# Writing y's high f16 halves by casting DMAs on GpSimd's queue in a two-layer graph attention kernel

## The chip, the cores and the metric

One Trainium2 chip, all eight of its cores. Each core computes 512 of the 4096 rows of the output and reads all keys and values. The metric is the device time of the slowest core in microseconds: 151.99 us, the median of two runs (151.87 to 152.11). In what follows PE is TensorE, DVE is VectorE, ACT is ScalarE, POOL is GpSimd and SP is SyncE, which only issues DMAs here.

## What is computed

```python
# x, y: 4096 x 128, adj: 4096 x 4096 of 0 and 1
h = relu(layernorm(x))
n = norm(h, axis=-1)
A = tanh(h @ h.T / (n @ n.T) * b / 8) * 8
A = exp(A) * adj
A = A / sum(A, axis=-1)
x = x + (A @ h) @ W.T + bias                  # layer 1
h = relu(layernorm(x))
cos = l2norm(h) @ l2norm(y).T
P = softmax(cos where adj is 1, else -1e7)
x = x + 0.5 * (P @ y) + 0.5 * h               # layer 2
```

## The kernel before

Keys come in 32 tiles of 128, in eight groups of four tiles. A step takes two or four tiles of keys against all or half of a core's 512 queries, always 1024 columns: PE makes scores in PSUM, ACT applies tanh and exp (layer 1) or exp (layer 2), DVE multiplies by the adjacency (`mask`, L687) and makes the low half of the weights (`low`, L694), PE multiplies weights by values. There are 32 steps, 16 of each layer.

To keep float32's accuracy at f16's speed, most operands are split in a high f16 part and a low one that holds the rest; scores and products are then sums of three matmuls. In the code layer 1's tensors have the index 0 and layer 2's the index 1. For layer 2 the keys are `yT` (the columns of y, in `keys[1]`) and the values are `y` (in `vals[1]`, where a tile takes 130 columns, 128 of them filled). SP loads a group of y in float32 to `rows` (L286) and of yT to `y_T` (L289, four slots). ACT makes the high halves by a copy with conversion: `split_yT(g)` (L478) after the load of yT, `split_yv(g)` (L482) after that of y. POOL makes the low halves by subtraction: `low_yT(g)` (L888) and `low_yv(g)` (L897), each after ACT's part of the group.

Layer 1's keys are normalized on the way: for each group of x, DVE makes mean and variance, POOL the reciprocal root `rstd_x(g)`, DVE normalizes with it (`norm_x(g)`, L605), ACT splits (`split_x(g)`, L448), DVE makes the low part (`low_x(g)`, L636) and the sum of squares (L629), POOL its reciprocal root `inv_x(g)`, and DVE makes of that the scale of the keys (`scale_x(g)`, L644). All of POOL's roots share one line, L869.

The order of work on each engine is written out by hand: tables (`SCALAR_AT`, `POOL_AT` and so on) give each piece of work of each group a beat, step i starts at beat 4 i, and each engine issues what is due beat by beat. Within a beat the order is that of the loops. Every engine runs its queue in order and waits on semaphores.

Of the kernel before, what the change touches and what calls it, by code (L numbers as in the profile page):

```python
# [25 lines left out]
ACT = mybir.ActivationFunctionType  # L26
# [31 lines left out]
    copy_keys=[None, -10, 4, 16, 20, 26, 26, 32],  # L58
    exps=[2, 4, 12, 15, 17, 21, 24, 29, 32, 36, 42, 45, 49, 55, 59, 62, None, None, None, None, None, None, None,
        None, None, None, None, None, None, None, None, None],  # L60
    split_yT=[20, 27, 44, 49, 62, 83, 85, 87],
    split_yv=[28, 40, 46, 63, 73, 79, 87, 108],
    square_y=[None, None, None, None, 61, 79, 99, None],
    copy_att=[54, 64],
    copy_att_T=[55, 64],
# [30 lines left out]
)  # L96

POOL_AT = dict(
    rstd_x=[-39, -38, -36, -24, -7, -7, -6, 4],
    inv_x=[-40, -11, -8, -7, -5, 2, 11, 11],  # L100
    bias_x=[7],
# [12 lines left out]
def two_layers(nc, x_keys, x_own, y_keys, yT, adjT, WT, bias, b, out):  # L114
# [43 lines left out]
    with ExitStack() as ctx:  # L158
# [57 lines left out]
        y_in = [one(f"y_in{g}") for g in range(NG)]  # L216
        yT_in = [one(f"yT_in{g}") for g in range(NG)]
        adj_in = [one(f"adj_in{g}") for g in range(NG)]
        (x_in_rest, const_in, w_in, res_in, twos_ready, ident_ready, x_bias,
         x_stats, x_mv, x_var, x_rstd, x_shift, x_h, x_h_act, x_hi, x_lo, x_ss, x_inv, x_scale, x_turned, x_keys_ready,  # L220
         q0_len, q0_f, q0_hi, q0_turned, q0_ready, q0_lo, x_z, values_ready, half_done,
         y_hi, yT_hi, y_ss, y_ss_max, y_lo, yT_lo, y_scale,
         scores_ready, scores_free, exp_ready, wts_ready, lo_ready, products_done,
         att_ready, sum_ready, att_turned, att_T_ready, proj_ready, x1_ready, s1_stats, s1_mv, s1_var,
         s1_rstd, c1_ready, s1_ss, s1_ss_max, s1_len, q1_f, q1_hi, q1_lo, q1_turned,
# [1 line left out]
            x_in_rest const_in w_in res_in twos_ready ident_ready x_bias  # L227
            x_stats x_mv x_var x_rstd x_shift x_h x_h_act x_hi x_lo x_ss x_inv x_scale x_turned x_keys_ready
            q0_len q0_f q0_hi q0_turned q0_ready q0_lo x_z values_ready half_done
            y_hi yT_hi y_ss y_ss_max y_lo yT_lo y_scale  # L230
            scores_ready scores_free exp_ready wts_ready lo_ready products_done
            att_ready sum_ready att_turned att_T_ready proj_ready x1_ready s1_stats s1_mv s1_var
            s1_rstd c1_ready s1_ss s1_ss_max s1_len q1_f q1_hi q1_lo q1_turned
# [60 lines left out]
        def _(pe):  # L294
# [49 lines left out]
            def scores(i):  # L344
                layer, t0, n, u0, un = steps[i]
                g = t0 // GT
                if i >= 2:
                    pe.wait_ge(scores_free, i - 1)
                if layer == 0:
                    pe.wait_ge(x_keys_ready, g + 1)  # L350
                    pe.wait_ge(q0_ready, 1)
                    if g >= NF:
                        pe.wait_ge(q0_hi, 1)
                        pe.wait_ge(q0_lo, 1)
                else:
                    pe.wait_ge(yT_hi, g + 1)
                    pe.wait_ge(yT_lo, g + 1)
                    pe.wait_ge(q1_hi, 1 if u0 + un <= HALF else 2)
                    pe.wait_ge(q1_lo, 1 if u0 + un <= HALF else 2)
                w = un * P  # L360
                if layer == 0 and g < NF:
                    for j in range(n):
                        t = t0 + j - g * GT
                        last = nc.tensor.matmul(S[i % 2][:, j * w:(j + 1) * w], keys32[:, g, t * P:(t + 1) * P],  # L364
                                                q32_T[:, u0 * P:u0 * P + w], start=True, stop=True)
                    last.then_inc(scores_ready, 1)
                    return
                q = q_T[layer][:, :, u0 * P:u0 * P + w]
                for j in range(n):
                    t = t0 + j - (NF * GT if layer == 0 else 0)  # L370
                    k = keys[layer][:, :, t * P:(t + 1) * P]
                    o = S[i % 2][:, j * w:(j + 1) * w]
                    nc.tensor.matmul(o, k[:, 0, :], q[:, 0, :], start=True, stop=False)  # L373
                    nc.tensor.matmul(o, k[:, 0, :], q[:, 1, :], start=False, stop=False)  # L374
                    last = nc.tensor.matmul(o, k[:, 1, :], q[:, 0, :], start=False, stop=True)  # L375
                last.then_inc(scores_ready, 1)

            def products(i):
                layer, t0, n, u0, un = steps[i]
                pe.wait_ge(*low_done(i))  # L380
                if i == 0:
                    pe.wait_ge(values_ready, 1)
                if layer == 1:
                    if is32(i):
                        pe.wait_ge(y_in[t0 // GT], 16)
                    else:
                        pe.wait_ge(y_hi, t0 // GT + 1)
                        pe.wait_ge(y_lo, t0 // GT + 1)
                w = un * P
                hi = wts[i % SLOTS][:, :].bitcast(BF16).rearrange("p (c two) -> p two c", two=2)[:, 1, :]  # L390
                lo = wts_lo[i % SLOTS]
                for u in range(u0, u0 + un):
                    h = u // HALF
                    first, final = i == first_of[layer, h], i == last_of[layer, h]
                    if first and layer == 1 and u % HALF == 0:
                        pe.wait_ge(att_ready, h + 1)
                    o = sums(h)[:, u % HALF, :]
                    for j in range(n):
                        c = slice(j * w + (u - u0) * P, j * w + (u - u0 + 1) * P)
                        if is32(i):  # L400
                            last = nc.tensor.matmul(o, wts[i % SLOTS][:, c], rows[:, t0 + j, 0:D + 1],  # L401
                                                    start=first and j == 0 and u % HALF == 0,
                                                    stop=final and j == n - 1, skip_group_check=True)
                            continue
                        v = vals[layer][:, :, t0 + j - (NF * GT if layer == 0 else 0), :]
                        nc.tensor.matmul(o, hi[:, c], v[:, 0, 0:D + 1], start=first and j == 0 and u % HALF == 0,  # L406
                                         stop=False, skip_group_check=True)
                        nc.tensor.matmul(o[:, 0:D], hi[:, c], v[:, 1, 0:D], start=False, stop=False,  # L408
                                         skip_group_check=True)
                        last = nc.tensor.matmul(o, lo[:, c], v[:, 0, 0:D + 1], start=False,  # L410
                                                stop=final and j == n - 1, skip_group_check=True)
                    if i == NS - 1 and u == HALF - 1:
                        last.then_inc(half_done, 1)
                last.then_inc(products_done, 1)
# [20 lines left out]
        def _(act):  # L435
# [37 lines left out]
                act.wait_ge(q0_turned, 1)  # L473
                nc.scalar.activation(q_T[0][:, 0, :], T[1][:, :], ACT.Copy).then_inc(q0_hi, 1)

            def split_yT(g):
                act.wait_ge(yT_in[g], 16)
                nc.scalar.activation(keys[1][:, 0, cols(g)], y_T[:, g % YSLOTS, :], ACT.Copy).then_inc(yT_hi, 1)  # L478

            def split_yv(g):  # L480
                act.wait_ge(y_in[g], 16)
                nc.scalar.activation(vals[1][:, 0, group(g), 0:D], rows[:, group(g), 0:D], ACT.Copy).then_inc(y_hi, 1)  # L482

            def square_y(g):
                act.wait_ge(y_in[g], 16)
                act.wait_ge(y_ss, g)
# [54 lines left out]
            for beat in BEATS:  # L541
# [13 lines left out]
                    copy_keys(g)  # L555
                for i in due(SCALAR_AT["exps"], beat):
                    exps(i)
                for g in due(SCALAR_AT["split_yT"], beat):
                    split_yT(g)
                for g in due(SCALAR_AT["split_yv"], beat):  # L560
                    split_yv(g)
                for g in due(SCALAR_AT["square_y"], beat):
                    square_y(g)
                for h in due(SCALAR_AT["copy_att"], beat):
# [288 lines left out]
        def _(pool):  # L853
# [25 lines left out]
            def bias_x():  # L879
# [3 lines left out]
                    last = nc.gpsimd.tensor_tensor(x_res[:, u, :], x_res[:, u, :], bias_row[:, :], ALU.add)  # L883
                last.then_inc(x_bias, 1)

            def low_yT(g):
                pool.wait_ge(yT_hi, g + 1)
                nc.gpsimd.tensor_tensor(keys[1][:, 1, cols(g)], y_T[:, g % YSLOTS, :], keys[1][:, 0, cols(g)],  # L888
                                        ALU.subtract).then_inc(yT_lo, 1)

# [2 lines left out]
                inverse_root(key_scale[1][:, group(g)], ss[1][:, group(g)], y_scale)  # L893

            def low_yv(g):
                pool.wait_ge(y_hi, g + 1)
                nc.gpsimd.tensor_tensor(vals[1][:, 1, group(g), 0:D], rows[:, group(g), 0:D],  # L897
                                        vals[1][:, 0, group(g), 0:D], ALU.subtract).then_inc(y_lo, 1)

# [8 lines left out]
            for beat in BEATS:  # L908
                for g in due(POOL_AT["rstd_x"], beat):
                    rstd_x(g)  # L910
                for g in due(POOL_AT["inv_x"], beat):
                    inv_x(g)
                for _ in due(POOL_AT["bias_x"], beat):
                    bias_x()
                for g in due(POOL_AT["low_yT"], beat):
                    low_yT(g)
                for g in due(POOL_AT["inv_y"], beat):
                    inv_y(g)
                for g in due(POOL_AT["low_yv"], beat):
                    low_yv(g)  # L920
                for h in due(POOL_AT["len_1"], beat):
                    len_1(h)
                for h in due(POOL_AT["rstd_1"], beat):
                    rstd_1(h)
# [30 lines left out]
```

## Time and profile before

| | us |
|---|---|
| median of the runs | 151.99 (151.87 to 152.11) |
| the profiled execution, its own time | 151.97 |
| its span (core 2, the slowest of eight) | 150.3 |
| spans of the eight cores | 145.1 to 150.3 |
| DVE busy | 121.1 (81%) |
| PE busy | 113.4 (75%) |
| ACT busy | 90.1 (60%) |
| POOL busy | 69.8 (46%) |

The profile shows one execution on core 2. A time in a row counts from the span's start. In a timeline a row is: start, duration, engine and line, operation, what is written from what, how many, and in brackets the idle time of the engine before it with what ended that idle time. SPq is SP's queue, where a DMA's issue is shown and not its transfer.

### The profile page before, as it was taken

To read this page: it belongs to the slowest core of one execution; us is meant where nothing else is said; L and a number is where in the kernel's file an instruction comes from. 1 tells how busy PE (TensorE), PEld (TensorE's weight loads), DVE (VectorE), ACT (ScalarE), POOL (GpSimd) and SP (SyncE) were. 2 spreads that over 40 slices of the span, in tenths; PEclk is the share of its full clock that TensorE was granted. 3 is DMA by queue.
4 is the path that set the end of the run, shared out by engine and by line. 5 is a ranking of instruction groups with operands and counts; after the bars stand their busy time and mean duration, and the time that the engine had idled before them with its cause. 6 is when DMAs were issued, how large, how long until landed. Compare 5 with 4: busy or idle time off the path is not lost.

```text
span 150.3 us, 3471 instructions; the slowest of 8 cores (145.1 to 150.3 us)
## 1 busy us (share of the span) xinstructions
PE 113.4 (75%) x1060; PEld 92.4 (61%) x1060; DVE 121.1 (81%) x335; ACT 90.1 (60%) x190; POOL 69.8 (46%) x61
## 2 busy tenths in 40 slices
PE   0230699199993599999298359999999999956991
PEld 0110444057891399998287259888999886635691
DVE  0764934999986998999994986657999999999943
ACT  0055279089939995999907732576996954603300
POOL 3070207093699421389900197415399705925000
PEclk9999999999999569999969956999999999997799
DMA  3399989972989700797300002000000000000001
GB/s 95 95 315 262 335 223 344 333 249 94 137 253 169 258 31 2 188 301 164 119 4 2 0 0 70 4 0 2 4 0 4 2 0 0 4 0 0 4 0 70
DMA packets 11649, 15.55 MB, mean 103 GB/s; under 512 B 752, under 2 KB 9456, under 8 KB 10608
## 3 DMA queue, kind: packets, MB, share of 16 engines
q1 hardware_dynamic: 11072, 14.95, 34.4%
q10 hardware_dynamic: 560, 0.39, 0.8%
q8 instruction: 9, 0.15, 0.4%
q14 instruction: 8, 0.07, 0.1%
HBM read 15.07 MB, written 0.26 MB: 102 GB/s over the span
## 4 chain that ended last, share of the span: by engine, by line
DVE 26%; PE 22%; issue 17%; DMA 16%; ACT 8%; SPq 5%; POOL 3%; DVEq 1%; ACTq 0%; POOLq 0%
DMA rows<-x_keys 11%; DVE wts L687 9%; DVE wts_lo L694 6%; DMA y_T<-yT 5%; PE O L401 4%; ACT wts L519 3%; ACT wts L505 3%; PE O L406 3%; PE S L373 3%; PE O L410 3%; PE S L374 3%; PE O L408 3%; PE S L375 2%; SPq L261 2%; POOL q_len L869 2%
## 5 line engine op out<-in xcount | busy, mean ns | idle before, releaser
L687 DVE TENSOR_TENSOR wts<-adj,wts 128x1024 f32<-128x1024 f32 x32 | 41.7, 1307 | 1.6 <-ACT wts L512 0.8
L406 PE MATMUL O<-vals,wts 128*128 128x129 f16 x176 | 33.4, 230 | 8.8 <-DVE wts_lo L694 8.5
L512 ACT ACTIVATE wts<-S,key_scale 128x256 f32<-128x256 f32 (+1 forms) x52 | 23.2, 530 | 20.3 <-PE S L375 14.5
L410 PE MATMUL O<-vals,wts_lo 128*128 128x129 f16 x176 | 33.7, 230 | 0.0
L408 PE MATMUL O<-vals,wts 128*128 128x128 f16 x176 | 33.6, 228 | 0.0
L373 PE MATMUL S<-q_T,keys 128*128 128x256 f16 (+1 forms) x92 | 28.0, 305 | 2.6 <-ACT keys L456 2.6
L694 DVE TENSOR_TENSOR wts_lo<-wts 128x1024 f16<-128x1024 f32 x22 | 29.3, 1334 | 0.8
L374 PE MATMUL S<-q_T,keys 128*128 128x256 f16 (+1 forms) x92 | 28.0, 304 | 0.0
L375 PE MATMUL S<-q_T,keys 128*128 128x256 f16 (+1 forms) x92 | 27.8, 302 | 0.0
L505 ACT ACTIVATE wts<-S,key_scale 128x256 f32<-128x256 f32 (+1 forms) x52 | 23.2, 529 | 5.7 <-DVE key_scale L644 3.9
L406 PEld LDWEIGHTS O<-vals,wts 128*128 128x128 bf16 x176 | 18.0, 102 | 11.3 <-issue 11.0
L401 PE MATMUL O<-rows,wts 128*128 128x129 f32 x160 | 21.1, 287 | 3.1 <-DVE wts L687 3.1
L401 PEld LDWEIGHTS O<-rows,wts 128*128 128x128 f32 x160 | 19.9, 202 | 4.2 <-issue 4.0
L869 POOL TENSOR_TENSOR key_scale<-sq_len,neg_half 128x4 f32<-128x4 f32 x8 | 13.5, 1691 | 18.7 <-DVE sq_len L674 18.7
L519 ACT ACTIVATE wts<-wts,shift_col 128x1024 f32<-128x1024 f32 x16 | 18.4, 1153 | 0.5
L408 PEld LDWEIGHTS O<-vals,wts 128*128 128x128 bf16 x176 | 18.2, 103 | 0.5
L869 POOL TENSOR_TENSOR rstd<-var_eps,neg_half 128x4 f32<-128x4 f32 x8 | 9.2, 1152 | 19.2 <-DVE var_eps L594 19.2
L410 PEld LDWEIGHTS O<-vals,wts_lo 128*128 128x128 f16 x176 | 17.9, 102 | 0.0
L583 DVE BATCH_NORM_STATS2 stats_x<-rows 128x6 f32<-128x128 f32 x32 | 7.0, 280 | 12.1 <-DMA rows<-x_keys 11.9
L888 POOL TENSOR_TENSOR keys<-y_T,keys 128x512 f16<-128x512 f32 x8 | 15.1, 1889 | 3.6 <-ACT keys L478 3.6
L869 POOL TENSOR_TENSOR inv<-sq_len,neg_half 128x4 f32<-128x4 f32 x8 | 12.0, 1508 | 7.4 <-DVE squares L629 7.4
L364 PE MATMUL S<-q_T,keys 128*128 128x512 f32 x24 | 13.2, 695 | 0.0
(78 smaller groups left out, 161.8 us busy)
## 6 DMA issues: line engine op xcount, KB each, us to landing
adj<-adjT SPq DMA_DIRECT2D x8, 1024.0 KB, 13.8
rows<-y_keys SPq DMA_DIRECT2D x8, 256.0 KB, 4.0
y_T<-yT SPq DMA_DIRECT2D x8, 256.0 KB, 4.2
rows<-x_keys SPq DMA_DIRECT2D x7, 256.0 KB, 13.2
x_res<-x_own SPq DMA_DIRECT2D x1, 256.0 KB, 11.3
out<-x_res ACTq DMA_DIRECT2D x2, 128.0 KB, 1.7
rows<-x_keys SPq DMA_DIRECT2D x1, 128.0 KB, 3.1
rows<-x_keys ACTq DMA_DIRECT2D x1, 128.0 KB, 3.4
```

The costliest lines, as they stand in the source:

```text
L373: nc.tensor.matmul(o, k[:, 0, :], q[:, 0, :], start=True, stop=False)
L374: nc.tensor.matmul(o, k[:, 0, :], q[:, 1, :], start=False, stop=False)
L375: last = nc.tensor.matmul(o, k[:, 1, :], q[:, 0, :], start=False, stop=True)
L401: last = nc.tensor.matmul(o, wts[i % SLOTS][:, c], rows[:, t0 + j, 0:D + 1], start=first and j == 0 and u % HALF == 0, stop=final and j == ...
L406: nc.tensor.matmul(o, hi[:, c], v[:, 0, 0:D + 1], start=first and j == 0 and u % HALF == 0, stop=False, skip_group_check=True)
L408: nc.tensor.matmul(o[:, 0:D], hi[:, c], v[:, 1, 0:D], start=False, stop=False, skip_group_check=True)
L410: last = nc.tensor.matmul(o, lo[:, c], v[:, 0, 0:D + 1], start=False, stop=final and j == n - 1, skip_group_check=True)
L505: last = nc.scalar.activation(e[:, c], S[i % 2][:, c], ACT.Tanh, scale=key_scale[0][:, t0 + j:t0 + j + 1])
L512: last = nc.scalar.activation(e[:, c], S[i % 2][:, c], ACT.Exp, scale=key_scale[1][:, t0 + j:t0 + j + 1])
L687: nc.vector.tensor_tensor(w, adj[:, t0:t0 + n, u0 * P:(u0 + un) * P], w, ALU.mult).then_inc(wts_ready, 1)
L694: nc.vector.tensor_tensor(wts_lo[i % SLOTS][:, :], w, hi, ALU.subtract).then_inc(lo_ready, 1)
L869: nc.gpsimd.tensor_tensor(out_, in_, neg_half[:, 0:in_.shape[1]], ALU.pow).then_inc(ready, 1)
```

## The change

ACT's two functions and their rows in its table go. On POOL two functions come that start DMAs from the inputs in DRAM (float32) straight to the f16 tiles `keys[1]` and `vals[1]`, with a semaphore for each group; the conversion takes place in the transfer. SP's loads of y and yT in float32 stay, since the low halves and the norms need them. The low halves' functions now wait for SP's load and for the casting DMA. PE waits for the casting DMAs' semaphores in place of ACT's.

```diff
 SCALAR_AT = dict(
-    split_yT=[20, 27, 44, 49, 62, 83, 85, 87],
-    split_yv=[28, 40, 46, 63, 73, 79, 87, 108],
...
 POOL_AT = dict(
+    cast_yT=[-5, -5, 0, 0, 8, 8, 13, 13],
+    cast_yv=[-5, -5, 0, 0, 8, 8, 13, 13],
...
-                    pe.wait_ge(yT_hi, g + 1)
+                    pe.wait_ge(yT_hi[g], 16)
...
-                        pe.wait_ge(y_hi, t0 // GT + 1)
+                        pe.wait_ge(y_hi[t0 // GT], 16)
...
-            def split_yT(g):
-                act.wait_ge(yT_in[g], 16)
-                nc.scalar.activation(keys[1][:, 0, cols(g)], y_T[:, g % YSLOTS, :], ACT.Copy).then_inc(yT_hi, 1)
-
-            def split_yv(g):
-                act.wait_ge(y_in[g], 16)
-                nc.scalar.activation(vals[1][:, 0, group(g), 0:D], rows[:, group(g), 0:D], ACT.Copy).then_inc(y_hi, 1)
...
+            def cast_yT(g):
+                pool.dma_start(keys[1][:, 0, cols(g)], yT[:, cols(g)]).then_inc(yT_hi[g], 16)
+
+            def cast_yv(g):
+                pool.dma_start(vals[1][:, 0, group(g), 0:D], y_keys[:, group(g), :]).then_inc(y_hi[g], 16)
+
             def low_yT(g):
-                pool.wait_ge(yT_hi, g + 1)
+                pool.wait_ge(yT_in[g], 16)
+                pool.wait_ge(yT_hi[g], 16)
...
             def low_yv(g):
-                pool.wait_ge(y_hi, g + 1)
+                pool.wait_ge(y_in[g], 16)
+                pool.wait_ge(y_hi[g], 16)
...
+                for g in due(POOL_AT["cast_yT"], beat):
+                    cast_yT(g)
+                for g in due(POOL_AT["cast_yv"], beat):
+                    cast_yv(g)
```

Where the new issues stand on POOL is best seen in its order. Before, around step 0 to 3 of layer 1 (L869 is a root: inv of groups 3, 4 and 5, rstd of groups 6 and 7; L888 is low_yT(0); L883 is bias_x):

```order
L869 TENSOR_TENSOR inv<-sq_len0,neg_half 128x4
L869 TENSOR_TENSOR rstd<-var_eps,neg_half 128x4
L869 TENSOR_TENSOR inv<-sq_len0,neg_half 128x4 x2
L869 TENSOR_TENSOR rstd<-var_eps,neg_half 128x4
L888 TENSOR_TENSOR keys1<-y_T,keys1 128x512
L883 TENSOR_TENSOR x_res<-x_res,bias_row 128x128 x4
L869 TENSOR_TENSOR inv<-sq_len0,neg_half 128x4 x2
```

The same stretch of POOL in the changed kernel, whose lines have moved: L859 is the root, L877 the cast of yT, L880 the cast of y, L885 low_yT(0), L873 bias_x.

```order
L859 TENSOR_TENSOR inv<-sq_len0,neg_half 128x4
L859 TENSOR_TENSOR rstd<-var_eps,neg_half 128x4
L859 TENSOR_TENSOR inv<-sq_len0,neg_half 128x4
L877 DMA keys1<-yT 128x512 x2
L880 DMA vals1<-y_keys 128x4x128 x2
L877 DMA keys1<-yT 128x512 x2
L880 DMA vals1<-y_keys 128x4x128 x2
L859 TENSOR_TENSOR inv<-sq_len0,neg_half 128x4
L859 TENSOR_TENSOR rstd<-var_eps,neg_half 128x4
L885 TENSOR_TENSOR keys1<-y_T,keys1 128x512
L873 TENSOR_TENSOR x_res<-x_res,bias_row 128x128 x4
L877 DMA keys1<-yT 128x512 x2
```

The pair inv of groups 4 and 5 is taken apart, and eight issues stand between them, ahead of rstd of group 7. Behind bias_x come four issues more, and only then inv of groups 6 and 7, which in the list of before come right behind bias_x.

On ACT, before, the same stretch of time (L456 copies transposed keys of layer 1 from PSUM, L478 is split_yT(0), L519 the exp of a step, L448 split_x(6)):

```order
L456 ACTIVATE keys0<-T0 128x2x512
L478 ACTIVATE keys1<-y_T 128x512
L519 ACTIVATE wts0<-wts0,shift_col 128x1024
L448 ACTIVATE vals0<-rows 128x4x128
L505 ACTIVATE wts1<-S0,key_scale0 128x256 x4
```

And in the changed kernel, where L458 copies the keys, L513 is the exp and L450 is split_x(6):

```order
L458 ACTIVATE keys0<-T0 128x2x512
L513 ACTIVATE wts0<-wts0,shift_col 128x1024
L450 ACTIVATE vals0<-rows 128x4x128
L499 ACTIVATE wts1<-S0,key_scale0 128x256 x4
```

Only the copy from y_T has gone; the rest keeps its order, here and in the 15 other places.

## Rows read from the trace of the kernel before

**Rows 1.** Busy us, share of the span and instructions of each engine, from the page.

```profile
PE 113.4 (75%) x1060; PEld 92.4 (61%) x1060; DVE 121.1 (81%) x335; ACT 90.1 (60%) x190; POOL 69.8 (46%) x61
```

**Rows 2.** Table by stretches, core 2; the first row names its columns.

```profile
core 2: us, PE busy (x) PEld busy (x) DVE busy (x) ACT busy (x) POOL busy (x), PEclk, DMA share, GB/s
42.30:47.20 4.90, 3.34 (x35) 2.94 (x33) 3.07 (x10) 2.99 (x6) 4.61 (x4) 1.00 0.80 255
47.20:79.00 31.80, 26.34 (x278) 23.73 (x278) 30.63 (x79) 26.35 (x49) 16.73 (x13) 0.85 0.49 133
```

**Rows 3.** The chain that ended last, 26 to 62 us: start, us, what.

```profile
37.12 7.00 DMA y_T<-yT
```

**Rows 4.** Timeline of ACT, 40 to 52 us.

```profile
40.88 1.05 ACT L456 ACTIVATE keys<-T 128x1024 f16<-128x1024 f16 x1
44.21 0.63 ACT L478 ACTIVATE keys<-y_T 128x512 f16<-128x512 f32 x1 [2.27 <-DMA y_T<-yT]
44.74 1.13 ACT L519 ACTIVATE wts<-wts,shift_col 128x1024 f32<-128x1024 f32 x1
45.78 0.61 ACT L448 ACTIVATE vals<-rows 128x512 f16<-128x512 f32 x1
```

**Rows 5.** Timeline of DVE, 42 to 66 us.

```profile
43.46 1.21 DVE L687 TENSOR_TENSOR wts<-adj,wts 128x1024 f32<-128x1024 f32 x1
46.50 0.72 DVE L636 SCALAR_TENSOR_TENSOR vals<-rows,vals 128x512 f16<-128x512 f32 x1 [1.83 <-ACT vals L448]
47.14 1.72 DVE L605 TENSOR_SCALAR rows<-rows,mv,rstd 128x128 f32<-128x128 f32 x4
48.77 1.21 DVE L687 TENSOR_TENSOR wts<-adj,wts 128x1024 f32<-128x1024 f32 x1
...
54.70 0.29 DVE L667 SCALAR_TENSOR_TENSOR squares_y<-rows 128x128 f32<-128x128 f32 x1
...
56.69 0.22 DVE L644 TENSOR_SCALAR key_scale<-inv,b_col 128x4 f32<-128x4 f32 x1
...
60.22 1.23 DVE L687 TENSOR_TENSOR wts<-adj,wts 128x1024 f32<-128x1024 f32 x1 [0.77 <-ACT wts L519]
```

**Rows 6.** Timeline of POOL, 31 to 54 us.

```profile
32.00 3.04 POOL L869 TENSOR_TENSOR inv<-sq_len,neg_half 128x4 f32<-128x4 f32 x1
38.84 1.01 POOL L869 TENSOR_TENSOR rstd<-var_eps,neg_half 128x4 f32<-128x4 f32 x1 [3.80 <-DVE var_eps L594]
39.82 3.45 POOL L869 TENSOR_TENSOR inv<-sq_len,neg_half 128x4 f32<-128x4 f32 x2
43.55 1.98 POOL L869 TENSOR_TENSOR rstd<-var_eps,neg_half 128x4 f32<-128x4 f32 x1 [0.29 <-DVE var_eps L594]
45.52 1.15 POOL L888 TENSOR_TENSOR keys<-y_T,keys 128x512 f16<-128x512 f32 x1
46.63 2.14 POOL L883 TENSOR_TENSOR x_res<-x_res,bias_row 128x128 f32<-128x128 f32 x4
```

**Rows 7.** Timeline of DVE on core 0, norm_x(7).

```profile
43.46 2.34 DVE L605 TENSOR_SCALAR rows<-rows,mv,rstd 128x128 f32<-128x128 f32 x4 [0.97 <-POOL rstd L869]
```

**Rows 8.** Groups by line, ACT: busy us, mean ns, idle before.

```profile
L482 ACT ACTIVATE vals<-rows 128x512 f16<-128x512 f32 x8 | 5.1, 643 | 0.0
L478 ACT ACTIVATE keys<-y_T 128x512 f16<-128x512 f32 x8 | 5.0, 645 | 2.3 <-DMA y_T<-yT 2.3
```

**Rows 9.** SP's issues of y and yT: ns min/median/max.

```profile
L286 SPq DMA_DIRECT2D rows<-y_keys x8: 378/378/963, 36.7 to 69.8; - x8
L289 SPq DMA_DIRECT2D y_T<-yT x8: 327/473/507, 37.1 to 89.8; - x8
```

**Rows 10.** Groups by line, POOL.

```profile
L888 POOL TENSOR_TENSOR keys<-y_T,keys 128x512 f16<-128x512 f32 x8 | 15.1, 1889 | 3.6 <-ACT keys L478 3.6
L897 POOL TENSOR_TENSOR vals<-rows,vals 128x512 f16<-128x512 f32 x8 | 12.5, 1571 | 1.1 <-ACT vals L482 1.1
```

**Rows 11.** Timeline of SP's queue: the load of y's group 1.

```profile
44.01 0.38 SPq L286 DMA_DIRECT2D rows<-y_keys  x1
```

More of the change, by code:

```diff
@@ L218, in two_layers @@
         adj_in = [one(f"adj_in{g}") for g in range(NG)]
+        yT_hi = [one(f"yT_hi{g}") for g in range(NG)]
+        y_hi = [one(f"y_hi{g}") for g in range(NG)]
         (x_in_rest, const_in, w_in, res_in, twos_ready, ident_ready, x_bias,
@@ L221, in two_layers @@
          q0_len, q0_f, q0_hi, q0_turned, q0_ready, q0_lo, x_z, values_ready, half_done,
-         y_hi, yT_hi, y_ss, y_ss_max, y_lo, yT_lo, y_scale,
+         y_ss, y_ss_max, y_lo, yT_lo, y_scale,
          scores_ready, scores_free, exp_ready, wts_ready, lo_ready, products_done,
@@ L229, in two_layers @@
             q0_len q0_f q0_hi q0_turned q0_ready q0_lo x_z values_ready half_done
-            y_hi yT_hi y_ss y_ss_max y_lo yT_lo y_scale
+            y_ss y_ss_max y_lo yT_lo y_scale
             scores_ready scores_free exp_ready wts_ready lo_ready products_done
@@ L557, in _ @@
                     exps(i)
[L558 to L561, printed above, removed]
                 for g in due(SCALAR_AT["square_y"], beat):
```

## The prediction

> **What bounds the kernel now.** I read the engines' shares first. DVE is busy 121.1 of 150.3 us, ACT 90.1 and POOL 69.8 [rows 1]. The change takes work from ACT and gives issues to POOL, so neither share decides; what decides is who waits for these two, and where. The table by stage answers the first half: from 47.2 to 79.0 us DVE is busy 30.63 of 31.80 us [rows 2]. A delay of DVE at the head of that stretch has no gap to vanish in. What follows it is the hand-over between the layers and then layer 2, a chain that starts from the products of that stretch, so such a delay reaches the end in full.
>
> The head of that stretch is where the chain that ended last runs over the change. It goes through the load y_T<-yT, 7.00 us long [rows 3], into ACT, which finishes L456 at 41.93 (40.88 + 1.05), waits 2.27 us for that load and only then runs L478, split_yT(0), at 44.21 [rows 4]. Behind it stands L448, split_x(6), at 45.78; DVE waits 1.83 us for it, runs L636 at 46.50 and at 47.14 L605, norm_x(7) [rows 5]. That looks like several us to win. But L605 has a second condition: the reciprocal root rstd of group 7 on POOL. In program order POOL does inv_x(4) and inv_x(5) (one row: 39.82, 3.45 us, ending 43.27), then rstd_x(7) from 43.55 to 45.53 [rows 6]. So without any y_T in the way L605 could have started at about 45.6, not earlier: 1.5 us is all that can be won there. On core 0 that second wait is already the one that ends last: its L605 waits 0.97 us for POOL's rstd [rows 7].
>
> **What the change removes.** Sixteen ACT instructions, 8 x 645 ns and 8 x 643 ns, 10.3 us [rows 8]. In 47.2 to 79.0 ACT is busy 26.35 of 31.80 us and DVE almost always [rows 2]; DVE waits for ACT there once, 0.77 us at 60.22 [rows 5]. I count those 0.77 us as won. The rest of the 10.3 us is time in which ACT was not waited for: price zero, and the cover is DVE's own queue, which is full. The wait for y_T of 2.27 us goes too, but what comes of it is bounded by rstd as above.
>
> **What the change adds.** Sixteen DMA issues on POOL. Eight of them (two yT, two y, two yT, two y) stand between inv_x(4) and inv_x(5), four after bias_x and ahead of inv_x(6) and inv_x(7), four behind inv_y(0), as the two lists of POOL show. They wait for nothing, so POOL runs into them at once, and POOL's queue is in order: rstd_x(7) now stands behind eight issues. Call their time X. Before, the inv pair ended at 43.27; now 43.27 + X. rstd_x(7) itself took 1.98 us beside a busy DVE; alone such an instruction takes 1.01 us [rows 6], and DVE now stands still, so rstd ends at about 44.3 + X and L605 starts at 44.4 + X in place of 47.14. **The shift of DVE is X - 2.74 us**, and behind L605 on DVE stand the mask of step 5, squares and scales of groups 4 to 7 and every later mask: all of layer 1's rest.
>
> No row shows a DMA issued by POOL, so X is bounded. From below: SP's issues of the same two tensors, 378 and 473 ns in the median [rows 9]; eight at 378 ns are 3.0 us. From above: the costliest ordinary POOL work on a tile of this size, 1889 ns [rows 10]; eight are 15.1 us. Between them I take what POOL itself needs for small things, since these issues are GpSimd work and not SP's: 1.01 us for the 128x4 root [rows 6] for each yT cast, whose piece is one run per partition, and 1571 ns, the mean of L897 [rows 10], for each y cast, which is written in four separate runs per partition (vals has 130 columns per tile, of which 128 are filled). Four of each: X = 4 x 1.01 + 4 x 1.57 = 10.3 us.
>
> The Trainium skill, DMA: Bandwidth & Descriptors, Specifications, gives the GpSimd path about 1 us to the first byte and SP's and ACT's path 0.6 us. By that figure as an estimate X would be 8 us and the time 156.5 us; SP's rows here [rows 9] are issue times and not first bytes, and no row so far shows POOL's.
>
> The four casts of groups 4 and 5 cost 2 x 1.01 + 2 x 1.57 = 5.2 us on POOL ahead of inv_x(6). Behind rstd's end that makes 1.15 (low_yT) + 2.14 (bias) [rows 6] + 5.2 + 1.0 = 9.5 us to the end of inv_x(6). DVE wants it for L644 at 56.69, which is 9.55 us after L605 [rows 5]. It just fits: price zero, but at 1.89 us a cast it is 7.6 in place of 5.2 and DVE waits about 2.3 us more. The last four casts lie before work that is wanted only in layer 2.
>
> The transfers: the first eight casts read 2.1 MB more, in a stretch where DMA was busy 0.80 of the time at 255 GB/s [rows 2]. What they can delay there is adjacency of groups 6 and 7 and y of group 1. The first of these that anyone reads is y of group 1, issued at 44.01 [rows 11] and read by DVE's L667 at 54.70 [rows 5], and DVE itself is shifted later. Price zero as long as POOL does not wait for the transfers.
>
> The waits of low_yT and low_yv for y_in and yT_in were there before through ACT. Their price is zero; what POOL makes there is wanted only in layer 2.
>
> **The sum**, against the profiled execution's own time of 151.97 us (span 150.3 and 1.7 around it; the median of the runs, 151.99, is the same): 151.97 + 10.3 - 2.74 - 0.77 = **158.8 us**. For other X: 151.5 at 3.0, 155.0 at 6.6, and at 15.1 with the 2.3 us of the second wait 165.9.
>
> **Rivals.** *Issues as cheap as SP's* (X from 3.0 to 6.6 us): DVE is shifted by 0.3 to 3.9 us and gets 0.77 back, 151.5 to 155.0 us: no difference, or none to speak of. For it: SP's rows. Against it: POOL's work on a 128x512 tile takes 1.15 us at its fastest, low_yT at 45.52 [rows 6]. It decides below 0.8 us a cast.
>
> *POOL is not held at all* (not slower): the issues pass to the DMA side and inv_x(5) starts at once. Then L605 starts at 45.6, 1.5 us earlier, and with 0.77 us at 60.22 the time is 149.7 us, or some tenths less where ACT's free time helps once more. It decides if X is under 2.7 us. Against it: on SP an issue holds the queue for 0.38 us and more.
>
> *POOL waits for the transfers*: if an issue lasts until there is room for its transfer, the eight last as long as what moves meanwhile: 2.1 MB of casts, 1.0 MB of adjacency, 0.5 MB of y, 3.7 MB at 255 GB/s [rows 2], 14.4 us, so 162.9 us. For it: y_T's 7.00 us in that crowd, where SP's issue was long over [rows 3].
>
> *DVE starves the issues*: POOL work beside a busy DVE took 1.98, 2.45 (3.45 less 1.0) and 3.04 us where it takes 1.01 alone [rows 6]. If casts suffer alike, the first one loses some 1.4 us until DVE stands still, and the four casts ahead of inv_x(6), beside a busy DVE, lose 1.0 to 1.4 us each, which DVE then waits for: 158.8 + 1.4 + 4.8 = 165.0 us. The Trainium skill, SBUF — State Buffer, Who interferes with whom, has this as a rule: a DVE instruction in a two-port mode locks GpSimd out and a GpSimd-issued DMA waits for its descriptors; by that page a tensor_tensor takes only the read side, so masks would not do it and tensor_scalar would. What row 39.82 shows is POOL's arithmetic slowed beside both kinds; no row shows descriptors.
>
> **How the numbers follow.** Chances: forecast (X from 6.6 to 15.1) 0.58; transfers 0.08; starved 0.08; cheap issues 0.18; POOL not held 0.08. Slower by over 2% (above 155.0) is the first three, 0.74. Within 2%, about what a measurement of this kernel can tell from no change, are the cheap issues and half of the last, 0.22. Faster is the other half of the last, 0.04. The range, 151.5 to 167 us, leaves out the last case and the tail above the starved one.
>
> **What would show it.** In the changed profile: eight DMA issues on POOL from about 42.3 us, their sum X, near 10 us; rstd of group 7 behind them; DVE waiting for it ahead of L605, from about 45.4 (the mask of step 4 and L636 behind it) to 54.7, some 9 us, where this core waited for ACT 1.83 us and core 0 for POOL 0.97, and DVE full again behind it; ACT 10 us less busy, without L478 and L482 and without the wait for y_T. DVE's busy time stays near 121 us. I am wrong if the sum X is under 6.6 us, if POOL lists the issues but inv_x(5) starts beside them, or if DVE's delay is made up before 79 us plus shift. A second wait of DVE, for POOL's inv at scale_x(6), would say that the casts cost more than 1.3 us each.

## The result, and the profile after

The changed kernel takes 156.9 us (median of 11 runs, 154.95 to 158.43) against 151.35 us for the kernel before (10 runs, 149.68 to 152.84): a ratio of **1.0353, 95% interval 1.0287 to 1.0419**, slower by about 5.5 us. A second comparison of the same two kernels gave 1.0371 (1.0301 to 1.0441). The profiled execution of the changed kernel took 155.27 us, span 153.7.

The page's shares, the answer to [rows 1], and its DMA queues:

```profile
PE 113.1 (74%) x1060; PEld 91.9 (60%) x1060; DVE 123.3 (80%) x335; ACT 82.7 (54%) x174; POOL 77.0 (50%) x77
...
q1 hardware_dynamic: 11072, 14.95, 34.1%
q0 software_dynamic: 5376, 2.10, 11.7%
...
keys<-yT POOLq DMA_DIRECT2D x8, 128.0 KB, 10.1
vals<-y_keys POOLq DMA_DIRECT2D x8, 128.0 KB, 11.9
```

ACT lost 7.4 us of work, POOL got 7.2 more, and DVE, which got nothing new to do, is busy 2.2 us longer. The sixteen casts land 10 to 12 us after their issue in the median.

Timeline of POOL, core 2, the answer to [rows 6]:

```profile
40.53 2.45 POOL L859 TENSOR_TENSOR inv<-sq_len,neg_half 128x4 f32<-128x4 f32 x1
42.94 1.29 POOL L877 DMA_DIRECT2D keys<-yT  x2
44.21 1.53 POOL L880 DMA_DIRECT2D vals<-y_keys  x2
45.70 1.12 POOL L877 DMA_DIRECT2D keys<-yT  x2
46.77 1.55 POOL L880 DMA_DIRECT2D vals<-y_keys  x2
48.27 1.09 POOL L859 TENSOR_TENSOR inv<-sq_len,neg_half 128x4 f32<-128x4 f32 x1
49.28 1.06 POOL L859 TENSOR_TENSOR rstd<-var_eps,neg_half 128x4 f32<-128x4 f32 x1
```

Eight issues hold POOL from 42.94 to 48.27: X = 5.33 us, about 0.6 us for a cast of yT and 0.76 for one of y. Timeline of DVE, core 2, the answer to [rows 5]:

```profile
44.17 1.22 DVE L677 TENSOR_TENSOR wts<-adj,wts 128x1024 f32<-128x1024 f32 x1
45.31 0.68 DVE L626 SCALAR_TENSOR_TENSOR vals<-rows,vals 128x512 f16<-128x512 f32 x1
50.45 2.32 DVE L595 TENSOR_SCALAR rows<-rows,mv,rstd 128x128 f32<-128x128 f32 x4 [4.46 <-POOL rstd L859]
52.69 1.49 DVE L677 TENSOR_TENSOR wts<-adj,wts 128x1024 f32<-128x1024 f32 x1
```

DVE's 1.83 us for ACT are gone, and 4.46 us for POOL's rstd stand in their place, on all eight cores within 0.01 us. How far the delay carries is read best from the starts of DVE's 32 masks, each less the start of mask 0 of its core, in the timelines (us, median of the eight cores; for L605, norm_x(7), likewise):

```
                  norm_x(7)  mask 5   mask 7  mask 14  mask 20  mask 31
before                17.86    20.1     28.4     53.5     79.1    112.5
after                 21.34    23.6     31.9     57.6     85.5    118.0
```

So 3.5 us are lost at norm_x(7), 0.6 more by mask 14, and 1.4 more by the last mask: 5.5 in all. These are the cores in the middle: the time is that of the slowest core, which can carry a wait of its own besides. The second and third piece are in no step of the prediction. (A median in us is over all executions of a kernel, a ratio over those in the faster of its two states; the profiles of the kernel before, of e1, e4 and e7 were taken in the slower one, and of the last three only rows of DVE and POOL are read.)

### The profile page after: what moved, and what is told of

Its sections match the earlier page's. It is cut to its first block, busy times and chain, and to the rows that moved or that the text cites. A ratio compares the mean times of both kernels' runs of the same rounds, so it can differ in the third digit from the quotient of the medians.

```text
span 153.7 us, 3471 instructions; the slowest of 8 cores (151.3 to 153.7 us)
## 1 busy us (share of the span) xinstructions
PE 113.1 (74%) x1060; PEld 91.9 (60%) x1060; DVE 123.3 (80%) x335; ACT 82.7 (54%) x174; POOL 77.0 (50%) x77
## 3 DMA queue, kind: packets, MB, share of 16 engines
q1 hardware_dynamic: 11072, 14.95, 34.1%
q0 software_dynamic: 5376, 2.10, 11.7%
HBM read 19.27 MB, written 0.26 MB: 127 GB/s over the span
## 4 chain that ended last, share of the span: by engine, by line
PE 33%; DVE 22%; DMA 18%; issue 12%; SPq 5%; POOL 5%; ACT 3%; DVEq 1%; ACTq 0%; POOLq 0%
DMA rows<-x_keys 11%; DVE wts L677 7%; PE O L403 6%; DVE wts_lo L684 4%; PE O L408 4%; DMA y_T<-yT 4%; PE O L412 4%; PE O L410 4%; PE S L375 4%; PE S L376 3%; PE S L377 3%; DVE squares_y L657 3%; SPq L263 2%; DMA rows<-y_keys 2%; POOL q_len L859 2%
## 5 line engine op out<-in xcount | busy, mean ns | idle before, releaser
L677 DVE TENSOR_TENSOR wts<-adj,wts 128x1024 f32<-128x1024 f32 x32 | 43.0, 1345 | 1.9 <-ACT wts L506 1.9
L408 PE MATMUL O<-vals,wts 128*128 128x129 f16 x176 | 32.7, 228 | 9.5 <-DVE wts_lo L684 9.5
L506 ACT ACTIVATE wts<-S,key_scale 128x256 f32<-128x256 f32 (+1 forms) x52 | 23.2, 524 | 24.4 <-PE S L377 18.9
L412 PE MATMUL O<-vals,wts_lo 128*128 128x129 f16 x176 | 32.8, 227 | 0.0
L410 PE MATMUL O<-vals,wts 128*128 128x128 f16 x176 | 32.7, 225 | 0.0
L375 PE MATMUL S<-q_T,keys 128*128 128x256 f16 (+1 forms) x92 | 27.6, 300 | 6.6 <-ACT wts L499 5.2
L376 PE MATMUL S<-q_T,keys 128*128 128x256 f16 (+1 forms) x92 | 27.6, 300 | 0.0
L377 PE MATMUL S<-q_T,keys 128*128 128x256 f16 (+1 forms) x92 | 27.6, 300 | 0.0
L403 PE MATMUL O<-rows,wts 128*128 128x129 f32 x160 | 21.3, 289 | 3.5 <-DVE wts L677 3.5
L859 POOL TENSOR_TENSOR key_scale<-sq_len,neg_half 128x4 f32<-128x4 f32 x8 | 13.5, 1690 | 20.2 <-DVE sq_len L664 20.2
L513 ACT ACTIVATE wts<-wts,shift_col 128x1024 f32<-128x1024 f32 x16 | 18.3, 1150 | 0.7
L859 POOL TENSOR_TENSOR rstd<-var_eps,neg_half 128x4 f32<-128x4 f32 x8 | 8.3, 1039 | 19.6 <-DVE var_eps L584 19.5
L859 POOL TENSOR_TENSOR inv<-sq_len,neg_half 128x4 f32<-128x4 f32 x8 | 12.7, 1614 | 5.3 <-DVE squares L619 5.3
L375 PEld LDWEIGHTS S<-q_T,keys 128*128 128x128 f16 x92 | 9.4, 102 | 8.8 <-issue 7.1
L366 PE MATMUL S<-q_T,keys 128*128 128x512 f32 x24 | 14.5, 750 | 0.0
```

Of the source, the lines that this page charges most:

```text
L506: last = nc.scalar.activation(e[:, c], S[i % 2][:, c], ACT.Exp, scale=key_scale[1][:, t0 + j:t0 + j + 1])
L677: nc.vector.tensor_tensor(w, adj[:, t0:t0 + n, u0 * P:(u0 + un) * P], w, ALU.mult).then_inc(wts_ready, 1)
L859: nc.gpsimd.tensor_tensor(out_, in_, neg_half[:, 0:in_.shape[1]], ALU.pow).then_inc(ready, 1)
```

## The experiments

Two theories to begin with. **P**: what counts is POOL's time at the place of the casts, since DVE waits for a root that stands behind them. **Q**: what counts is the transfers, 4.2 MB more read from HBM (15.07 to 19.27 MB) in the crowd of loads. A third, **R**, for the rest of the loss: POOL's low halves now run at other moments, where they hold DVE's operations of two inputs. Mask starts are medians as above, e1 to e12 are the runs.

```
                             mask 5  mask 7  mask 14  mask 20  mask 31    ratio to before (95%)
e2  POOL filler               23.9    32.2    56.6     82.1     115.5     1.0287 (1.0151 to 1.0422)
e1  casts behind rstd         18.9    31.0    56.7     84.6     117.1     1.0418 (1.0329 to 1.0507)
e5  and lows late             18.9    30.8    54.1     82.3     114.8     1.0182 (1.0075 to 1.0288)
e7  and low_yT(0) late        18.9    30.7    54.3     82.0     114.5     1.0031 (0.9993 to 1.0069)
e8  four casts ahead          20.4    30.4    54.0     81.6     114.0     1.0183 (1.0123 to 1.0242)
e3  lows late                 23.6    32.2    55.7     83.8     116.3     1.0295 (1.0210 to 1.0380)
a2  after, again              23.6    31.9    57.8     86.1     118.6     1.0371 (1.0301 to 1.0441)
e10 lows late, again          23.6    31.9    55.7     83.7     116.2     1.0194 (1.0138 to 1.0251)
e6  before, lows late         20.1    28.4    52.3     78.9     112.2     0.9952 (0.9910 to 0.9993)
e4  before, ACT twice         20.3    28.5    53.8     79.6     113.3     1.0011 (0.9967 to 1.0056)
e9  casts in idle time        19.4    27.5    53.0     81.0     113.5     1.0067 (1.0010 to 1.0125)
e12 and low_yT(5) late        19.4    27.5    53.0     79.8     113.1     1.0016 (0.9973 to 1.0060)
```

**POOL's time alone, without a transfer (e2).** In the kernel before:

```diff
+    fill=[0],
+                for k in range(5):
+                    nc.gpsimd.tensor_tensor(filler[:, k, :], filler[:, 5, :], neg_half[:, 0:4], ALU.pow)
```

> The kernel before, with five root operations of 128x4 into a scratch tile put on POOL at the place where the casts stand in the changed kernel, between inv_x(4) and inv_x(5); no cast, no transfer, ScalarE keeps its splits. At 1.0 to 1.1 us each they hold POOL about 5.3 us, as long as the eight casts did. Theory P: the wait of VectorE's L605 for rstd shows at about 4.5 us on all cores, and the time is that of before plus 3.4: 154 to 155.5 us. Theory Q: POOL's time there is covered, 151 to 152 us.

Timelines of POOL, core 2, and of DVE, core 4:

```profile
41.04 5.28 POOL L891 TENSOR_TENSOR filler<-filler,neg_half 128x4 f32<-128x4 f32 x5
46.29 1.00 POOL L872 TENSOR_TENSOR inv<-sq_len,neg_half 128x4 f32<-128x4 f32 x1
47.27 1.00 POOL L872 TENSOR_TENSOR rstd<-var_eps,neg_half 128x4 f32<-128x4 f32 x1
...
47.46 2.34 DVE L607 TENSOR_SCALAR rows<-rows,mv,rstd 128x128 f32<-128x128 f32 x4 [4.88 <-POOL rstd L872]
```

5.28 us of POOL give the same wait (1.95 to 4.88 us by core), mask 5 is 3.8 us late, and the time is 153.82 against 150.43 us, 3.4 us more. No byte was moved for it. P holds for the first piece, and Q isn't needed there.

**The casts behind the root (e1).**

```diff
-    cast_yT=[-5, -5, 0, 0, 8, 8, 13, 13],
-    cast_yv=[-5, -5, 0, 0, 8, 8, 13, 13],
+    cast_yT=[5, 5, 5, 5, 12, 12, 13, 13],
+    cast_yv=[5, 5, 5, 5, 12, 12, 13, 13],
```

> The changed kernel with its first eight casts issued behind the last layer-norm root of x (rstd_x(7)) instead of ahead of it, and the last eight behind inv_x(6) and inv_x(7); all sixteen casts and their bytes stay. Theory P (the place in POOL's order: VectorE's L595 waits while POOL issues the casts that stand ahead of the root): VectorE's wait of 4.46 us for rstd falls under 0.7 us, mask 5 starts at 20.1 to 20.4 us behind mask 0 as it did before the change (23.3 to 24.3 with it), and of the 5.5 us lost about 3.4 come back: 153 to 154 us, with the rest left in the bunch of low halves. Theory Q (the transfers themselves: 2 MB more that pass the queues while x and y are loaded): nothing comes back, 155.5 to 157.5 us.

The wait for rstd fell to 0.98 us and mask 5 starts at 18.9, earlier than in either kernel, but the time is 156.39 us: nothing came back. Core 7, POOL and then DVE, shows why:

```profile
48.80 3.00 POOL L880 DMA_DIRECT2D vals<-y_keys  x4
56.79 1.16 POOL L885 TENSOR_TENSOR keys<-y_T,keys 128x512 f16<-128x512 f32 x1 [4.99 <-DMA keys<-yT]
57.92 1.68 POOL L873 TENSOR_TENSOR x_res<-x_res,bias_row 128x128 f32<-128x128 f32 x4
59.57 2.02 POOL L859 TENSOR_TENSOR inv<-sq_len,neg_half 128x4 f32<-128x4 f32 x2
...
60.77 0.23 DVE L634 TENSOR_SCALAR key_scale<-inv,b_col 128x4 f32<-128x4 f32 x1 [5.22 <-POOL inv L859]
```

The wait moved: low_yT(0) now reaches the head of POOL's queue before its cast has landed, waits 4.99 us, and inv_x(6) stands behind it; DVE waits for that root 1.5 to 5.2 us on all cores. My expectation of 153 to 154 us missed this.

**Without that wait, and the dose (e5, e7, e8).** e5 is e1 with four low halves moved as in e3 below. e7 is e5 with low_yT(0) behind inv_x(6) and inv_x(7):

```diff
-    low_yT=[6, 19, 19, 22, 28, 35, 36, 41],
+    low_yT=[11, 19, 19, 22, 28, 35, 36, 41],
```

e8 is e7 with four of the casts ahead of the root again (cast_yv likewise):

```diff
-    cast_yT=[5, 5, 5, 5, 12, 12, 13, 13],
+    cast_yT=[-5, -5, 5, 5, 12, 12, 13, 13],
```

> Both moves together: casts behind rstd_x(7), and the four low halves behind inv_y(2). Theories P and R together: all 5.5 us come back, 150.5 to 151.8 us, about the kernel before, as ScalarE's 10.3 us were covered there but for 0.8 us. Theory Q: 155 us or more. If ScalarE's splits did cost more than that 0.8 us, it ends below 150 us.

> Casts behind rstd_x(7), the four low halves behind inv_y(2), and now also low_yT(0) behind inv_x(6) and inv_x(7): in the run without this last move POOL stood in low_yT(0) until its cast had landed, the two roots stood behind it, and VectorE waited for inv 1.5 to 5.7 us at mask 7. Theory P (only what stands behind a cast in POOL's order pays, for its issue or for its landing): that wait goes, mask 7 starts at 26.5 to 27 (30.8 without the move, 28.4 in the kernel before), and the time is 1 to 2 us below the kernel before: 148.5 to 150.5. Theory Q (the transfers pay): the time stays at 153 to 155.

> As the run before it, but with four of the casts (2.7 us of POOL) ahead of rstd_x(7) again, where the changed kernel has eight (5.3 us). Theory P, with a wait that follows the issue time one for one: VectorE's wait for rstd is 4.46 less 2.65, 1.8 us on all cores (1.0 with none ahead), mask 5 starts 0.8 us later than with none, and the time is 0.5 to 1 us above that run. Theory Q: no difference between them.

e5 is 1.8% above the kernel before, its four runs between 152.8 and 156.2 us, where the expectation was to be level with it: on six of the eight cores it kept the wait for inv of e1, 1.9 to 5.7 us. In e7 no wait for rstd over 1 us and none for inv is left, and at 152.56 against 151.72 us it can't be told from the kernel before. That speaks against Q, which expected 153 to 155 us for it, but it is not the 1 to 2 us below the kernel before that P expected either. Mask 7 did not come forward as expected (30.7, not 27): from mask 5 to mask 7 DVE took 12.0 us on core 4 where it takes 8.05 before, now by slow operations instead of a wait. Timeline of DVE in e7, core 4:

```profile
44.90 1.12 DVE L595 TENSOR_SCALAR rows<-rows,mv,rstd 128x128 f32<-128x128 f32 x4 [0.97 <-POOL rstd L859]
...
50.21 1.02 DVE L626 SCALAR_TENSOR_TENSOR vals<-rows,vals 128x512 f16<-128x512 f32 x1
51.16 1.47 DVE L677 TENSOR_TENSOR wts<-adj,wts 128x1024 f32<-128x1024 f32 x1
52.55 0.54 DVE L657 SCALAR_TENSOR_TENSOR squares_y<-rows 128x128 f32<-128x128 f32 x1
...
54.74 2.00 DVE L657 SCALAR_TENSOR_TENSOR squares_y<-rows 128x128 f32<-128x128 f32 x1
```

The last four of these took 0.68, 1.22, 0.28 and 0.29 us before; POOL's bias_x runs beside the first three (50.18 to 53.41) and its inv_x pair and low_yT(0) beside the last (53.37 to 56.59). e8 has the wait at 2.00 us on all cores, between 0.97 with no cast ahead and 4.46 with eight, as P wants; it expected 1.8. Its time, 2.0 us above e7, is more than the 0.5 to 1 us expected, and the median of its mask starts behind mask 7 is no later than e7's. In the profiled execution its two slowest cores, 0 and 5 (151.9 and 152.2 us; the others 146.2 to 149.0), wait for rows of y; core 0:

```profile
68.54 0.29 DVE L657 SCALAR_TENSOR_TENSOR squares_y<-rows 128x128 f32<-128x128 f32 x1 [3.00 <-DMA rows<-y_keys]
```

On core 5 it is 2.26 us, on the others 0.4 at the most. So late transfers account for this execution; that they do so in the other runs of e8 isn't shown.

**The low halves (e3, a2, e10, e6).**

```diff
-    low_yT=[6, 14, 15, 22, 28, 35, 36, 41],
-    inv_y=[12, 13, 20, 22, 34, 35, 41, 51],
-    low_yv=[17, 17, 21, 24, 42, 44, 46, 68],
+    low_yT=[6, 19, 19, 22, 28, 35, 36, 41],
+    inv_y=[12, 13, 18, 22, 34, 35, 41, 51],
+    low_yv=[19, 19, 21, 24, 42, 44, 46, 68],
```

> The changed kernel with low_yT(1), low_yT(2), low_yv(0) and low_yv(1), which POOL runs in a row there, moved behind inv_y(2), so that they do not stand between the masks 10 and 13; the casts stay where they are. Theory R (four two-input operations of POOL in a row hold VectorE's operation of two inputs, 6.5 us for one mask on cores 0, 3 and 7): mask 13 starts about 52 us behind mask 0 (53.7 with the change, 48.5 before), and 1.8 us come back: about 155 us. Without R (those 1.8 us come of rows that land late): 156 to 157.5 us, mask 13 at 53.7.

> The changed kernel unchanged, beside the two runs that follow on the same chip: 3.5% above the kernel before by the first comparison, 156 to 157.5 us.

> The changed kernel with the four low halves behind inv_y(2), as in the earlier run of it, now on the same chip as the changed kernel and in more rounds. Theory R: 1.5 to 2 us below the changed kernel, as the earlier run's masks had it (last mask 116.3 against 118.0). Without R: equal within 0.5 us.

> The kernel before with the same four low halves behind inv_y(2) as in the run that moved them in the changed kernel; nothing else. Theory R (POOL's and VectorE's two-input operations slow each other wherever they meet: 2.18 us instead of 1.22 for a mask): mask 14 starts 1 to 2 us earlier than 53.5, and the time falls to 149.5 to 150.5. Without R: no change from before (150.4 to 151.4).

What they are about is best seen in the changed kernel on core 0, POOL and DVE:

```profile
67.61 1.94 POOL L859 TENSOR_TENSOR key_scale<-sq_len,neg_half 128x4 f32<-128x4 f32 x1
69.54 2.26 POOL L885 TENSOR_TENSOR keys<-y_T,keys 128x512 f16<-128x512 f32 x2
71.77 2.27 POOL L895 TENSOR_TENSOR vals<-rows,vals 128x512 f16<-128x512 f32 x2
...
68.59 6.54 DVE L677 TENSOR_TENSOR wts<-adj,wts 128x1024 f32<-128x1024 f32 x1
```

One mask takes 6.54 us instead of 1.22: POOL's five operations run without a gap up to 74.04, and the mask ends 1.1 us later, its own time. So it is on four cores; on core 4 an operation of squares_y takes 5.53 us. Before, on core 0, the two pairs alternated with DVE, no operation of which took more than 2.19:

```profile
61.17 4.26 POOL L888 TENSOR_TENSOR keys<-y_T,keys 128x512 f16<-128x512 f32 x2
65.40 4.31 POOL L897 TENSOR_TENSOR vals<-rows,vals 128x512 f16<-128x512 f32 x2
...
62.24 2.19 DVE L687 TENSOR_TENSOR wts<-adj,wts 128x1024 f32<-128x1024 f32 x1
```

The four low halves run in one row there too, so that alone doesn't make the hold. From mask 8 to mask 14 DVE is busy 20.2 to 20.4 us before, 21.3 to 21.5 on cores 2, 5 and 6 of the changed kernel, where the engines alternate, and 21.9 to 22.0 on the four with the long mask. The Trainium skill, SBUF — State Buffer, Who interferes with whom, has the rule: a DVE instruction with two SBUF inputs contends with a GpSimd instruction that reads SBUF. The trace agrees, with 6.54 and 2.18 us where 1.22 is undisturbed.

With the four moved, no mask is longer than 2.18 us, mask 14 starts 2.1 us earlier (55.7 against 57.8), DVE is busy 20.2 to 20.5 us from mask 8 to mask 14 (e10; 21.9 to 22.0 on seven cores of a2), and on the same chip 157.38 us become 154.96: R holds, for 2.4 us of the changed kernel. e3, the same edit, had 154.84 us, 1.0295, in a comparison of fewer runs. In the kernel before the same move brings mask 14 forward by 1.2 us, of which 0.2 are left at the last mask, and half a per cent in time (151.23 against 151.72 us, where 149.5 to 150.5 was expected). Mask 14 comes as R expected, but not by R: DVE is as busy from mask 8 to mask 14 as without the move, 20.2 to 20.5 us. What went is a wait for PE ahead of layer 2, which five cores of the kernel before have; core 0:

```profile
77.05 0.61 DVE L707 SCALAR_TENSOR_TENSOR x<-T,inv_sum,x_res 128x128 f32<-128x128 f32 x2 [1.75 <-PE T L334]
```

The kernel before with this move is the only version here that is below the kernel before, and it has no cast in it.

**ACT's work (e4).** In the kernel before:

```diff
+                nc.scalar.activation(keys[1][:, 1, cols(g)], y_T[:, g % YSLOTS, :], ACT.Copy)
+                nc.scalar.activation(vals[1][:, 1, group(g), 0:D], rows[:, group(g), 0:D], ACT.Copy)
```

> The kernel before, with each of ScalarE's sixteen splits of y issued twice (the extra one into the low half, which POOL writes afterwards anyway), so that ScalarE is busy 10.3 us longer; no cast, and POOL's order is that of before. If the removed ScalarE work was covered, as the prediction has it (all but 0.77 us at one mask): 151 to 152.5 us. If ScalarE's time lay on the path, so that its removal should have paid: 156 us or more.

152.13 against 151.72 us, ratio 1.0011, at the most 0.6%: sixteen more splits on ACT cost next to nothing, so ACT had room for them. That taking the splits away wins as little is argued from this; no run takes them away alone.

**All casts in POOL's idle time (e9, e12).**

e9 (cast_yv likewise; inv_y and low_yv as in e3):

```diff
-    cast_yT=[-5, -5, 0, 0, 8, 8, 13, 13],
+    cast_yT=[12, 12, 12, 12, 20, 20, 20, 20],
-    low_yT=[6, 14, 15, 22, 28, 35, 36, 41],
+    low_yT=[14, 19, 19, 22, 28, 35, 36, 41],
```

e12, from e9:

```diff
-    low_yT=[14, 19, 19, 22, 28, 35, 36, 41],
+    low_yT=[14, 19, 19, 22, 28, 36, 36, 41],
```

> Every cast in a stretch where POOL stood idle before: eight behind inv_x(7) (POOL idle for 6.1 us there) and eight behind inv_y(2) and the low halves (idle for 8.5 us ahead of q_len); low_yT(0) behind inv_y(1); bias_x stands behind rstd_x(7) as in the kernel before but for low_yT(0). In the run with the casts right behind rstd_x(7), bias_x was pushed from VectorE's norm_x(7) into its squares and masks, and VectorE took 11.7 to 12.2 us from mask 5 to mask 7 where the kernel before takes 8.1 to 8.3, without a wait: operations of two inputs at up to twice their time. Theory P with R (issue times hidden in idle time, no new meeting of POOL's and VectorE's operations): mask 5 to 7 at 8.1 to 8.6, the last mask 0 to 1.5 us earlier than before's 112.5, time 0 to 1.2 us below the kernel before. Theory Q: 2 us or more above it.

> The run with all casts in idle stretches, with one more move: low_yT(5) behind inv_y(5). In all runs with casts it starts as soon as inv_y(4) is done and meets mask 19, which then takes 2.18 us in place of 1.22; in the kernel before it had to wait for ScalarE's split (2.76 us on core 4) and so came later. Theory R: mask 19 takes 1.22 us again, from mask 14 to mask 20 VectorE is about 1 us faster (28.0 without the move), and the last mask starts at about 112.5 behind mask 0 (113.5 without it); the time is about that of the kernel before, 0 to 0.5% above. Without R on the path: last mask at 113.5, 0.7% above the kernel before.

In e9 mask 7 is 1.0 us ahead of the kernel before, as expected. Then DVE waits on every core for rows of y that land late, 0.7 to 4.1 us; core 0:

```profile
63.47 0.29 DVE L657 SCALAR_TENSOR_TENSOR squares_y<-rows 128x128 f32<-128x128 f32 x1 [2.14 <-DMA rows<-y_keys]
```

Here Q has its share, and the time, expected 0 to 1.2 us below the kernel before, is 0.7% above it: on core 4 eight casts, issued from 50.2 to 55.6 us, meet the loads of y that SP issues from 54.1 us on. And from mask 14 to mask 20 DVE takes 28.0 us where the kernel before takes 25.5; by the table it is 27.6 to 28.3 in the changed kernel and in every run with casts up to here. One cause is low_yT(5). Before, it waited for ACT's split; now it starts at once and meets mask 19. Core 4, the kernel before and the changed one:

```profile
106.74 3.96 POOL L888 TENSOR_TENSOR keys<-y_T,keys 128x512 f16<-128x512 f32 x1 [2.76 <-ACT keys L478]
...
107.51 1.67 POOL L885 TENSOR_TENSOR keys<-y_T,keys 128x512 f16<-128x512 f32 x1
...
108.08 2.18 DVE L677 TENSOR_TENSOR wts<-adj,wts 128x1024 f32<-128x1024 f32 x1
```

e12 moves it: mask 19 takes 1.22 us again, mask 20 starts 1.2 us earlier than in e9, but only 0.4 us are left at the last mask (0.8 was given back, since low_yT(5) to (7) now run as one row, 6.30 us on core 4, beside later masks). Rows of y still land late on seven of its cores, 0.7 to 4.7 us. What else makes the stretch from mask 14 to mask 20 longer stays open. At 151.3 against 150.73 us the kernel with the casts is level with the one before.

## Why the prediction was right or wrong

The direction, the size within 2 us (158.8 forecast, 156.9 measured) and the place of the main loss were right. X was not, nor was the price of the low halves, and the shift was read from an untypical core; that these errors offset each other is luck. With X as measured the forecast would have been 151.97 + 5.33 - 2.74 - 0.77 = 153.8 us, in what the prediction calls "no difference, or none to speak of".

**X, the term that was mis-sized.** "X = 4 x 1.01 + 4 x 1.57 = 10.3 us" took POOL's arithmetic as the measure of its DMA issues; it measured 5.33 us. By the prediction's own condition ("wrong if the sum X is under 6.6 us") this step failed. SP's issues, 0.38 and 0.47 us [rows 9], were the nearer rows: POOL took 1.3 to 2 times as long as they. The four separate runs of a y cast cost 0.16 us a cast, a quarter more and not half as much again. By the figure of the Trainium skill, DMA: Bandwidth & Descriptors, Specifications, the estimate was 8 us; the trace has 5.33, and the measurement decides.

**The shift X - 2.74 held.** With X = 5.33 it gives 2.59 us; on core 2 norm_x(7) went from 18.74 to 21.34 us behind mask 0, 2.60. But core 2 was the wrong core to take 2.74 from. The page shows the slowest core, and there ACT had held norm_x(7) 0.88 us longer than on the five cores that waited for POOL already (17.86, [rows 7]). On those the shift was 3.48 us. That core 0 waited for POOL stood in the prediction and wasn't carried into the sum: 0.9 us. The 0.77 us that the sum counts as won is of the same kind: such a wait ahead of mask 8 stood on core 2 (0.77) and core 4 (0.35) and on no other, so most cores had none to win.

**"The waits of low_yT and low_yv ... price is zero" failed.** Nobody waits for those low halves, but where they run they slow DVE: four of them hold a mask for up to 6.5 us, and low_yT(5), no longer held up by ACT, meets mask 19. For the four it was not the wait for ACT that had kept them apart: on core 0 of the kernel before they run in one row as well, and why they hold DVE in the changed kernel and not there stays open. With X = 5.33 the prediction's sum is a loss of 1.8 us, and the cores in the middle lost 5.5; the 3.7 us between are the 0.9 and the 0.8 of the last paragraph and 2.0 behind norm_x(7), where the move of four low halves gives 2.4 back. DVE's busy time, "near 121 us", is 123.3: slower operations, not more of them. The prediction had read POOL's arithmetic slowed beside DVE (the row at 39.82), but it priced that for the issues alone and not for the low halves and the masks.

**What held.** ACT had room for 10.3 us more (e4), and nothing shows that their going won more than the sum has; the page shows ACT 7.4 us less busy. The wait for y_T went and on core 2 the 0.77 us at mask 8 with it. The second wait, for inv_x(6), didn't come in the changed kernel; it came in e1, by landing and not by issue. Transfers cost DVE 0.3 to 0.75 us on three cores of the changed kernel; in a2, the same kernel, it is 3.84 us on one core, the slowest. Such a wait on a single core comes without casts as well (1.24 us in the kernel before, 2.91 in e2), so the casts can't be charged with it; in e9, where other loads are issued beside them, all cores have it.

**The rivals.** Issues as cheap as SP's had the right X, and too low a time, as it left the low halves out as well. POOL does not wait for transfers: 0.6 to 0.76 us an issue with 10 to 12 us to landing. DVE does not starve the issues: in e7, on core 4, norm_x(7) took 1.12 us at 44.90 beside four casts of 2.45 us, which is their time elsewhere, and the four casts ahead of inv_x(6) in the changed kernel, beside a busy DVE, took 2.65 us. POOL is held: inv_x(5) starts behind the eighth issue.

## What to carry to other kernels

Work that is moved to an idle engine is priced by what stands behind it in that engine's queue and who waits for that: eight issues of 0.67 us ahead of one root cost 3.5 us, behind it none at that root. A consumer on the same queue that waits for such a transfer must stand well behind the issue, or everything after it pays the landing time. Where a wait is removed, ask what it had kept apart, as low_yT(5) and mask 19 here; and take the terms of a sum from the typical core, not only from the one whose page is printed.

## What the runs showed of the hardware

A run of POOL's operations held one two-input operation of DVE until its end, 6.54 us in place of 1.22; elsewhere the two engines alternate at about 2.2 us each. Both happen with the same instructions, on different cores of one execution; what decides between them stays open. In all twenty holds of over 3.5 us that the traces show (after, a2 and e1) low halves followed without a gap, and in nineteen of them DVE's operation began while the root ahead of the low halves ran, 0.3 to 1.2 us after its start; whether that is the condition is not tested. Operations of one tensor feel POOL too: norm_x(7) took 2.32 us beside low_yT(0) and bias_x (after) and 1.12 beside casts (e7). A casting DMA is dear for its bytes: 2.10 MB written in 5376 packets took 11.7% of the sixteen engines' span, SP's 14.95 MB took 34.1%, 5.6 against 2.3% for each MB. A cast's packets carry 390 bytes in the mean and SP's 1350; whether the small packets or the conversion make it dear isn't shown. POOL's issues of a cast of yT took 0.6 us both with DVE standing still (after) and with it at work (e7).
